# Layer 0 of a two-layer decoder: half-precision down projections for the experts, part of the next turn's mixes moved to GpSimd, and seven waits reordered

**Profiler page.** How to read it: one execution, slowest core, us unless ns; L and a number is a source line. 1 busy time by engine, 2 the same in 40 slices (tenths; PEclk the granted TensorE clock), 3 DMA queues, 4 the chain that set the end, 5 groups by cost and what they waited for, 6 DMA issues and landing times.

```text
span 1233.2 us, 22854 instructions
## 1 busy us (share of the span) xinstructions
PE 1159.6 (94%) x8404; PEld 961.0 (78%) x8404; DVE 824.4 (67%) x2625; ACT 646.1 (52%) x1363; POOL 154.1 (12%) x189
## 2 busy tenths in 40 slices
PE   7899999999999989999989999988999999999996
PEld 6668887767888767888876788876787878888874
DVE  6725568755657773567874665687788778697663
ACT  3246542246632325554224754276676776958662
POOL 5799506000000000000000000010000000000000
PEclk9999999999999998999999999989988899998998
DMA  9100000100000100000010201120000000001000
GB/s 341 79 18 1 1 2 1 52 18 2 2 1 1 52 19 1 2 1 1 18 36 1 72 2 44 44 69 1 1 18 9 27 10 26 1 27 35 15 12 17
DMA packets 21388, 33.27 MB, mean 27 GB/s; under 512 B 11424, under 2 KB 12192, under 8 KB 20128
## 3 DMA queue, kind: packets, MB, share of 16 engines
q1 hardware_dynamic: 21280, 31.82, 7.7%
HBM read 27.62 MB, written 4.19 MB: 26 GB/s over the span
## 4 chain that ended last, share of the span: by engine, by line
PE 77%; DVE 14%; ACT 6%; issue 2%; DMA 0%; DVEq 0%; SPq 0%; ACTq 0%
PE ps L491 41%; PE ps L747 7%; PE ps L643 4%; PE ps L635 2%; PE ps L633 2%; PE ps L661 2%; PE ps L660 2%; DVE z L1607 2%; DVE arena L1420 2%; DVE arena L1804 2%; PE ps L659 2%; PE ps L599 1%; PE ps L740 1%; PE ps L899 1%; PE ps L506 1%
## 5 line engine op out<-in xcount | busy, mean ns | idle before, releaser
L491 PE MATMUL ps<-wts,arena 128*128 128x256 f32 (+2 forms) x1008 | 198.5, 353 | 17.6 <-DVE arena L1464 6.6
L491 PEld LDWEIGHTS ps<-wts,arena 128*128 128x128 f32 (+1 forms) x1008 | 151.3, 152 | 55.1 <-DVE arena L1464 7.7
L491 PE MATMUL ps<-arena,wts 128*128 128x256 f16 (+1 forms) x1344 | 184.3, 291 | 6.0 <-DVE arena L1420 6.0
L491 PEld LDWEIGHTS ps<-arena,wts 128*128 128x128 f16 (+1 forms) x1344 | 150.5, 113 | 32.5 <-DVE arena L1420 6.0
L1607 DVE SCALAR_TENSOR_TENSOR z<-ps,small,z 128x256 f32<-128x256 f32 x256 | 123.8, 484 | 41.4 <-PE ps L747 26.9
L747 PE MATMUL ps<-wts,pq 128*128 128x256 f32 x512 | 122.3, 384 | 4.8 <-DVE z L1607 4.8
L1218 ACT ACTIVATE pq<-ps 128x512 f32<-128x512 f32 x72 | 43.0, 597 | 149.8 <-PE ps L491 149.4
L1492 DVE CUSTOM_DVE_ANT_0 pq<-ps,mb 128x128 f32<-128x128 f32 x128 | 36.8, 287 | 114.6 <-PE ps L635 113.9
L747 PEld LDWEIGHTS ps<-wts,pq 128*128 128x128 f32 x512 | 93.6, 192 | 17.3 <-issue 3.1
L1088 ACT ACTIVATE arena<-ps 128x512 f32<-128x512 f32 (+2 forms) x112 | 63.8, 580 | 63.1 <-PE ps L491 46.9
L1284 ACT ACT_TABLE_LOAD x70 | 89.8, 1283 | 1.2
(11 more groups left out here) (286 smaller groups left out, 2374.6 us busy)
## 6 DMA issues: line engine op xcount, KB each, us to landing
cT<-in_cT SPq DMA_DIRECT2D x16, 256.0 KB, 2.8
wts<-in_up SPq DMA_DIRECT2D x1, 2304.0 KB, 18.5
wts<-in_down SPq DMA_DIRECT2D x1, 2304.0 KB, 24.0
xT<-in_xT SPq DMA_DIRECT2D x8, 256.0 KB, 4.2
xin<-in_x SPq DMA_DIRECT2D x8, 256.0 KB, 2.9
xmid<-xin SPq DMA_DIRECT2D x8, 256.0 KB, 2.0
wts<-in_w SPq DMA_DIRECT2D x2, 1024.0 KB, 4.8
wts<-in_c SPq DMA_DIRECT2D x16, 128.0 KB, 3.0
```

What stands on the lines that cost most here:

```text
L491: ins = mm(out_, l, r, start=(n == 0), stop=(n == len(pairs) - 1))
```

**Starting point.**

| | us |
|---|---|
| median of three runs (lowest to highest) | 1243.38 (1233.08 to 1250.18) |
| the profiled execution: its own time | 1234.96 |
| its span | 1233.2 |
| TensorE busy (PE) | 1159.6, 94% |
| VectorE busy | 824.4, 67% |
| ScalarE busy | 646.1, 52% |
| GpSimd busy | 154.1, 12% |
| TensorE busy in 230.0 to 257.3 (second turn, end of rwkv) | 22.46 of 27.30 |
| TensorE busy in 285.0 to 346.0 (second turn, attention units) | 57.08 of 61.00 |
| TensorE, VectorE, ScalarE busy in 346.0 to 392.0 (second turn, moe) | 46.00, 27.53, 15.99 |
| TensorE, VectorE busy in 392.0 to 409.0 (the end of it) | 16.04, 15.81 of 17.00 |

**Reference program.**

```python
# 1: RWKV; four mixes of a token with the one before it
xx = shift(x) - x                       # neighbour minus own
xr = x + xx * time_mix_r                # also xv, xk, xg
r, k, v = xr @ W_r.T, xk @ W_k.T, xv @ W_v.T
g = sigmoid(xg @ W_g.T)
y = (rwkv_scan(r, k, v, w) * g) @ W_o.T
x = layernorm(x + layernorm(y) * gamma + beta)
# 2: causal cross-attention, 16 heads of 64, keys and values from ctx
x = layernorm(x + softmax(q @ k.T * scale + mask) @ v @ Wo.T + bo)
# 3: experts of 256 -> 128 -> 256: 2 shared ones, 16 routed ones with the 4 best gates of each token
act_e = gelu(x @ up_e.T)
shared = sum over 2 of act_e @ down_e.T
routed = sum over 16 of gate_e * act_e @ down_e.T
x = layernorm(x + shared + routed)
```

**Patch.**

1. Down projections: ScalarE copies the gelu's result into a float16 high part (`ahi`), GpSimd subtracts it from the whole for the low part (`alo`), and TensorE makes three float16 products for each float32 one. GpSimd splits the down weights beforehand in nine more blocks of the stage `halves` (`halfd`), ahead of Wk's and Wv's. The gates take over the factor 1/UPS. The buffers of the activations become four instead of two for each sequence, and the pairs of both sequences form one stream in which down follows up by two pairs.
2. Mixes: GpSimd makes the difference xx and the mixes for k and g (`entering`), between the low parts, in both sequences' shares of the stage; VectorE keeps those for r and v, behind the pairs e = 14 and 16.
3. Order: the first half of K's projections stands ahead of the second `y` projection, whose bank is fixed, as the first one's is; VectorE makes the context's low part ahead of its last rwkv step; `route2(0)` moves from the attention stage to the start of moe; ScalarE copies two transposed score tiles ahead of an exponential; the second sequence's out projection, transposes and router shift by a pair or so.

```diff
         def expert_down(s, e):
-            eng.wait_ge(*pe.at("up", s, e, "out"))
-            act = abuf(s, e)
+            eng.wait_ge(*pe.at("alo", s, e))
+            act = ahalf(s, e)
+            def pairs(j, t):
+                return [(act[:, a_, j, t * P:t * P + P], dnh[:, 2 * (e + j):2 * (e + j) + 2, b_, :])
+                        for a_, b_ in THREE]
...
                 o = take(("dn", s, e + j), ("dn", s, e + j, "out"))
                 for t in range(TT):
-                    ins = mm(o[:, t * C:t * C + C], act[:, j, t * P:t * P + P], down[:, e + j, :],
-                             start=True, stop=True)
+                    ins = group(o[:, t * C:t * C + C], pairs(j, t))
...
-            rowproj(1, "y", wo, carve_r(1)["ag"], [("ag", 1)])
             pe.stage("attn")
...
+            keys(0, 0, 4)
+            rowproj(1, "y", wo, carve_r(1)["ag"], [("ag", 1)], 7)
+            keys(0, 4, AM)
...
+            stream = [(s, e) for s in range(NS) for e in range(0, NE, 2)]
+            for i in range(len(stream) + 2):
+                if i < len(stream):
+                    expert_up(*stream[i])
+                if i == 0:
+                    for m in range(6, AM, 2):
+                        turn_out(1, m)
+                    out_proj(1)
+                if i >= 2:
+                    expert_down(*stream[i - 2])
...
# ScalarE, behind each gelu
+                    A(ahalf(s, e)[:, 0], abuf(s, e), ACT.Copy).then_inc(*act.up(("ahi", s, e)))
...
# VectorE, moe
-                    if s == 1 and e in (4, 10) and g < TURNS - 1:
-                        s_ = (4, 10).index(e)
-                        eng.wait_ge(*v.at("xT", s_))
-                        mixes(s_)
-                        v.mark(("mixed_x", s_))
+                    if e in (14, 16) and g < TURNS - 1:
+                        eng.wait_ge(*v.at("shifted", s))
+                        mixed(s, e // 2 - 7)
+                        if e == 16:
+                            v.mark(("mixed_x", s))
...
# GpSimd
+        def entering(s, e):
+            r, x = carve_r(s), xT[s]
+            xx = r["xx"]
+            if e == 2:
+                eng.wait_ge(*po.at("xT", s))
+                G.tensor_tensor(xx[:, :, 1:T], x[:, :, 0:T - 1], x[:, :, 1:T], ALU.subtract).then_inc(*po.up())
+                G.tensor_tensor(xx[:, :, 0:1], x[:, :, 1:2], x[:, :, 0:1], ALU.subtract).then_inc(
+                    *po.up(("shifted", s)))
+            if e in (4, 10):
+                i = 2 if e == 4 else 3
+                dst = r[("xk", "xg")[i - 2]]
+                eng.wait_ge(*po.own())
+                for k in range(KC):
+                    G.tensor_scalar(dst[:, k, :], xx[:, k, :], mix[:, i, k:k + 1], None, ALU.mult).then_inc(*po.up())
+            if e in (6, 12):
+                dst = r[("xk", "xg")[e // 12]]
+                eng.wait_ge(*po.own())
+                G.tensor_tensor(dst, dst, x[:, :, :], ALU.add).then_inc(*po.up(("mixed_p", s) if e == 12 else None))
+        def lows():
+            for s in range(NS):
+                for e in range(0, NE, 2):
+                    hi, lo = (ahalf(s, e)[:, i] for i in range(2))
+                    eng.wait_ge(*po.at("ahi", s, e))
+                    G.tensor_tensor(lo, abuf(s, e), hi, ALU.subtract).then_inc(*po.up(("alo", s, e)))
+                    if po.turn < TURNS - 1:
+                        entering(s, e)
...
-                ("halves", up, uph, None), ("halfk", wkk, wkh, ("K", NS - 1, AM - 2)),
+                ("halves", up, uph, None), ("halfd", down, dnh, None), ("halfk", wkk, wkh, ("K", NS - 1, AM - 2)),
                 ("halfv", wvv, wvh, ("Vp", NS - 1, TT - 1, 1)), ("halfq", wq, wqh, ("Q", NS - 1, AM - 2)),
...
+            if mark == "halfq":
+                po.turn = 0
+                po.stage("low")
+                lows()
```

More of the change, by code:

```diff
@@ L327, in abuf, with ahalf @@
         def abuf(s, e):
-            i = s * 2 + e // 2 % 2
+            i = (s * NE + e) // 2 % 4
             return pq[:, i * 2 * T:(i + 1) * 2 * T].rearrange("p (j t) -> p j t", j=2)
+        def ahalf(s, e):
+            i = 4 + (s * NE + e) // 2 % 4
+            return pq[:, i * 2 * T:(i + 1) * 2 * T].bitcast(F16).rearrange("p (i j t) -> p i j t", i=2, j=2)
         def flat(x):
@@ L396, in build @@
         mix = sb("mix", [P, 4, KC])
+        dnh = flat(down).bitcast(F16).rearrange("p (n i e) -> p n i e", i=2, e=P)
         uph = flat(up).bitcast(F16).rearrange("p (n i e) -> p n i e", i=2, e=ED)
@@ L548, in entering @@
                     return [("mixed", s, i), (w,)] if pe.turn == 0 else []
+                if pe.turn:
+                    eng.wait_ge(*pe.at("mixed_x", s, ago=1))
+                    eng.wait_ge(*pe.at("mixed_p", s, ago=1))
                 colproj(s, "rT", wr, r["xr"], entering(0, "W_r"), 0, 2)
@@ L727, in expert_down @@
             def expert_down(s, e):
-                eng.wait_ge(*pe.at("up", s, e, "out"))
-                act = abuf(s, e)
-                for j in range(2):
[L731 to L744, removed]
+                eng.wait_ge(*pe.at("alo", s, e))
[3 more added lines that the diff above has]
+                            for a_, b_ in THREE]
+                if e == 0:
+                    o = take(("shared", s), ("shared", s, "out"))
+                    for t in range(TT):
+                        ins = group(o[:, t * C:t * C + C], pairs(0, t) + pairs(1, t))
+                    ins.then_inc(*pe.up(("shared", s)))
+                    return
+                for j in range(2):
                     o = take(("dn", s, e + j), ("dn", s, e + j, "out"))
                     for t in range(TT):
-                        ins = mm(o[:, t * C:t * C + C], act[:, j, t * P:t * P + P], down[:, e + j, :],
-                                 start=True, stop=True)
+                        ins = group(o[:, t * C:t * C + C], pairs(j, t))
                     ins.then_inc(*pe.up(("dn", s, e + j)))
@@ L764, in _, with keys @@
                             eng.wait_ge(*pe.at("W_o"))
-                        rowproj(0, "y", wo, carve_r(0)["ag"], [("ag", 0)])
+                        rowproj(0, "y", wo, carve_r(0)["ag"], [("ag", 0)], 6)
                     if u >= 3 and u % 2:
                         rwkv_mix(*RUNITS[u - 3][0:2])
-                rowproj(1, "y", wo, carve_r(1)["ag"], [("ag", 1)])
                 pe.stage("attn")
+                def keys(s, m0, m1):
+                    if g == 0:
+                        colproj(s, "K", wkk, cT[s], [("cT", s)], m0, m1)
+                    else:
+                        colproj3(s, "K", wkh, cTh[s], [("cTl", s), ("halfk",)], m1, m0)
+                if g == 0:
+                    eng.wait_ge(*pe.at("wkv"))
+                    eng.wait_ge(*pe.at("rows"))
+                keys(0, 0, 4)
+                rowproj(1, "y", wo, carve_r(1)["ag"], [("ag", 1)], 7)
+                keys(0, 4, AM)
                 def queries(s, m0, m1, b=None):
@@ L778, in _ @@
                 for s in range(NS):
[L779 to L784, removed]
+                    if s:
+                        keys(s, 0, AM)
                     if s == NS - 1:
@@ L820, in _ @@
                 eng.wait_ge(*pe.at("halves"))
+                eng.wait_ge(*pe.at("halfd"))
                 pe.stage("moe")
[L822 to L838, removed]
+                stream = [(s, e) for s in range(NS) for e in range(0, NE, 2)]
[8 more added lines that the diff above has]
+                        expert_down(*stream[i - 2])
+                    if i == 6:
+                        transposes(1, "zT2", z2[1], ("z2", 1))
+                    if i == 8:
+                        router(1)
             pe.turn = None
@@ L1205, in _ @@
                         queries(1, 4 + 2 * n)
+                    if n in (3, 4):
+                        attn_pt(n - 3, *UNITS[n - 3])
                     if n < len(UNITS):
                         attn_exp(n, *UNITS[n])
-                    if 0 <= n - 3 < len(UNITS):
+                    if 2 <= n - 3 < len(UNITS):
                         attn_pt(n - 3, *UNITS[n - 3])
@@ L1212, in _ @@
                 act.stage("moe")
[L1213 to L1229, removed]
+                stream = [(s, e) for s in range(NS) for e in range(0, NE, 2)]
+                for i, (s, e) in enumerate(stream):
+                    eng.wait_ge(*act.at("up", s, e))
+                    if i >= 4:
+                        s4, e4 = stream[i - 4]
+                        eng.wait_ge(*act.at(*(("dn", s4, e4 + 1) if e4 else ("shared", s4))))
+                    A(flat(abuf(s, e)), psv(("up", s, e)), ACT.Gelu, scale=1.0 / UPS).then_inc(
+                        *act.up(("up", s, e, "out")))
+                    eng.wait_ge(*act.own())
+                    A(ahalf(s, e)[:, 0], abuf(s, e), ACT.Copy).then_inc(*act.up(("ahi", s, e)))
+                    if i == 0:
+                        for m in range(6, AM, 2):
+                            turned(1, m)
+                    if i == 3:
```

(59 more changed lines are left out.)

**Estimate beforehand.** The prediction took TensorE to bound layer 0's moe stage. Its terms summed as 1243 - 30 - 3 - 6 + 6 + 2 = 1212 us, taken as 1210 us, with 1195 to 1226 as the range.

**Effect.** The kernel now needs 3.1% less time.

The changed kernel takes 1200.96 us (median of six runs, 1199.17 to 1206.62) against 1238.66 us before in the same rounds (1233.08 to 1250.18): a ratio of 0.969, 95% interval 0.964 to 0.974. The profiled execution's span went from 1233.2 to 1200.6 us, 32.6 us less. TensorE is busy for 1129.4 us of it, 94% as before; GpSimd for 322.1 instead of 154.1.

A forecast was written before the change was run, and what follows sets the result against it.

The forecast's parts named there:

- The direction: Whole kernel: chances 0.74 faster by over 2%, 0.22 within 2%, 0.04 slower by over 2%.
- the main term: Layer 0's moe stage: float16 down products take 1.31 us a pair instead of 1.73, saving 30 us in all.
- the moved mixes: Moe stage: VectorE's mixes shrink to pieces under 1 us, ending TensorE's 1 us standstill in three turns; saves 3 us.
- the order: End of rwkv: keys ahead of the second y product fill part of TensorE's 4.8 us idle; saves 6 us.
- GpSimd's lateness in the first turn: First turn's low parts start at 160 us, about when TensorE wants them; costs 2 us.
- The charge for VectorE: Moe stage, first sequence: VectorE's sums and other work nearly level with TensorE's 2.62 us period; costs 6 us.
- the way to no gain that was named: GpSimd's and VectorE's SBUF traffic slow each other, a pair takes 3 us again, time stays near 1240 us.

**Why the prediction was right, and where its terms were not.**

The forecast was 1210 us, in 1195 to 1226: 33 us less than the 1243 us that had been measured of the kernel before. The measured time is 1201 us, 38 us less than the 1238.7 us of the same rounds. The direction and the main term were right. Three of the small terms were put two to six times too low: the moved mixes and the order, which save time, and GpSimd's lateness in the first turn, which costs time. That these errors in part cancelled was luck.

**Main cause: the float16 down products.** TensorE bounds the moe stage, and a pair's down products went from 1.73 us to 1.31 us on it, as forecast; 72 pairs make 30 us. With the down products put back to float32 and everything else of the change kept, the kernel took 1236.3 us, 0.998 of the kernel before (0.994 to 1.003): without them the rest of the change brings no gain that can be measured. 28 us of the difference lie in layer 0, close to the 30 us. The order and the moved mixes save about what the new low parts cost: in that run the rwkv and attn stages are 18.3 us shorter than before (some 5 us of it a slow stretch of the run before), and the moe stages 10.6 us longer. The one stream of pairs, in which down follows up by two pairs, was kept in every run, so its own share is not known.

**The mixes were charged against the wrong kernel.** The prediction took 3 us, the idle time that it had read in three turns of the kernel before, 1 us each. In the first turn that idle time was in fact 2.84 us, with 3.5 us at a clock of 0.52 behind it (the kernel before: its TensorE timeline, and the busy time by stretches):

```profile
203.73 3.64 PE L747 MATMUL ps<-wts,pq 128*128 128x256 f32 x8 [2.84 <-DVE z L1607]
...
203.70:207.20 3.50, 3.47 (x9) 2.60 (x10) 3.08 (x7) 0.00 (x0) 3.29 (x4) 0.52 0.00 0
```

In all, the waits for VectorE's gated sums were 4.8 us, and some 1.7 us went to the lower clock, so that some 6.5 us were there to gain. More important, with shorter pairs there is less slack behind which VectorE can hide a block of 4 us of mixes: its gated sums take about 2.2 us, and a pair leaves 2.62 - 2.2 = 0.4 us instead of 0.8. With all mixes on VectorE again the changed kernel took 1225.4 us, 24 us more (15 to 31 us in the four runs), with 21.5 us of TensorE waiting for VectorE's sums, and slow products behind the waits. The move does not add 3 us to the gain of the products; without it two thirds of the whole gain of 38 us would be lost (by the four runs, two fifths to four fifths).

**The order was worth more than the 6 us taken.** With it undone the kernel took 1218.1 us, 17 us more. The prediction looked at the end of rwkv alone, where 3.0 us of waits at the two y products of the second turn became 0.6. Before:

```profile
243.57 1.97 PE L491 MATMUL ps<-wts,arena 128*128 128x256 f32 x8 [1.44 <-DVE pq L1451]
...
248.09 1.99 PE L491 MATMUL ps<-wts,arena 128*128 128x256 f32 x8 [1.54 <-DVE arena L1464]
```

The other pieces count as well. In the four turns TensorE's waits at the y products are 12.2 us with the order undone and 1.0 us with it, those ahead of the values 2.9 us and none, and those for ScalarE's copies of the transposed score tiles 7.0 and 3.3 us. At the start of the second turn's moe stage two waits, 2.14 and 1.46 us with the order undone, become one of 1.94 us; the granted clock behind them is 0.65 and 1.00, though behind the same 1.94 us it was 0.68 in the run with float32 down products. The pieces were undone together, and no run gives the price of each.

**GpSimd's lateness in the first turn was put at 2 us; it is 11.** In the changed kernel TensorE waits 8.5 us for the first low part, and the next products run at half clock, which adds 2.6 us (6.56 us for three groups of 12 that take 1.31 us each at full clock). One error was in reading: the block of the split that begins at 117.16 us in the kernel before was taken as the first of Wq; counted from the first one at 38 us it is the last of Wv, so that the low parts start one block, 4.7 us, later than forecast, at 164.6 us. TensorE wanted the first from 157.35 us, so that 3.8 us of the wait would have been left without that block. The other error was to price a wait of TensorE by its length alone. With the low parts ahead of the splits of Wk and Wv the first moe stage was 11.1 us shorter; the whole kernel gained only some 5 us (1196.0 us), since the later splits then held the second turn, whose rwkv and attn stages took 6.1 us more.

**The charge for VectorE was about right.** 6 us were taken for VectorE being nearly level with TensorE in the moe stage; in the changed kernel TensorE waits for VectorE's gated sums 2.8 us and for the shared sum 1.4 us between 140 and 600 us. And the way to no gain that was named, VectorE's sums slowed by GpSimd's SBUF traffic, did not come about: a gated sum takes 484 ns in both kernels, and the pairs follow at 2.62 us.

The three parts, undone one at a time, cost 35, 24 and 17 us, 76 us in all, where the whole change gains 38. Even if the 11 us that the low parts cost in the first turn are taken off, that is far more than 38: the parts aren't additive. The mixes show one reason: what a block of VectorE costs TensorE depends on how short the pairs are. Whether the order and the products act on each other is not shown.

**What to carry to other kernels.**

When the engine that bounds a stage gets shorter work, work out again what slack the others have in the new period: a block that was nearly hidden before can eat most of the gain. A wait of TensorE of more than a microsecond or two is to be priced with the products behind it, at the granted clock they get. And when one engine's setup is put ahead of work that another waits for, count its blocks to the moment at which they are wanted; the setup that is wanted later can go behind.

**What the runs showed of the hardware that was not expected.**

**A short idle time of TensorE can cost its length again.** Behind the wait of 8.48 us the granted clock was 0.50 from 165.8 to 171.0 us and 0.99 after that; behind waits of 2.75 and 3.14 us, in the kernel with all mixes on VectorE, it was 0.63 and 0.54 for the next 4.6 and 6.3 us. Not every wait does it: behind 1.94 us in the second turn of the changed kernel the next 5.3 us ran at 1.00, and behind the same 1.94 us a turn later 7.6 us ran at 0.78. Why one and not the other is not shown. The Trainium skill, page "TensorE: Matmul & The Clock Gate", section "What's actually happening", has two levels, 1.2 and 2.4 GHz, with "the default state is throttled, and activity releases the throttle"; the trace agrees with two levels, 12 float16 products taking 2.54 us at a granted clock of 0.50 and 1.31 us at 1.00.

**GpSimd slows only some of VectorE's instructions, and those a lot.** The gated sum, which reads PSUM and SBUF, takes 484 ns whether GpSimd works or not. The context's low part, which reads two tensors in SBUF, takes 684 ns at the median before and up to 1640 ns in the turn in which GpSimd splits weights. Even routing instructions of 32 elements are stretched, from 0.19 us to about 1 us, when they start under a GpSimd instruction: the two below end at 378.53 us, when GpSimd's low part of 377.33 to 378.49 is done, and at 379.53 us, when its difference of 378.44 to 379.47 is. Both, and two mixes behind them, stand on the chain that ended last after the change (start, length, what):

```profile
377.51 1.04 DVE small L1605
378.57 0.97 DVE small L1607
382.08 0.89 DVE arena L1439 x2
```

The two mixes, which read two tensors in SBUF as well and start under GpSimd's own mix (381.76 to 382.69 us), take 484 and 479 ns, no more than without it. And the norm's scaling of 256 columns, with a single SBUF tensor as its input, was stretched from 406 ns at the median to 964 ns at 358.73 us, under a GpSimd sum of 358.28 to 359.55 us.

The Trainium skill, page "GPSIMD Engine Reference", section "8. Key points", says that GpSimd "Shares its SBUF interfaces with VectorE — contention with DVE instructions in a 2-port perf mode or with two SBUF inputs"; the routing instructions and the context's low part agree with it for two SBUF inputs, the two mixes show no such contention, and no run here shows in which mode an instruction ran.
